# A graph network kernel: the relation layer's lookup stage moved into the second attention loop and the relation loop

### What is the reference?

```python
W = (W3 @ a)[:, 0]
w_src, w_dst, w_rel = W[:d], W[d:2*d], W[2*d:]
rel_e = rel_emb[etype]                        # 200 relations
score = h[src] @ w_src + h[dst] @ w_dst + rel_e @ w_rel
alpha = exp(leaky_relu(score))[:, None]
alpha = alpha / sum(alpha, axis=1)            # as the reference has it
msg   = (h[src] + rel_e) @ weight_neighbor * alpha
agg   = segment_sum(msg, dst)
```

### Which lines change?

The lookup stage goes. `W3 @ a` and the relation scores are computed in the first attention stage, before VectorE's loop, from loads that SyncE issues behind those of the first two batches. The relation score of every edge is looked up in the second attention loop (`C == 1`): one load of 512 KB, four passes over 128x2048 on ScalarE (distance and one-hot, twice), 32 small products and one reduction a batch. The destination score is looked up in the relation loop, one turn ahead: one load of 512 KB, one one-hot tile on VectorE, 16 small products, one reduction and one addition a turn. In the relation stage half of the sums is zeroed by ScalarE.

```diff
 # program: lookup_dst is gone; relation_steps(k, acc) follows the epilogue
+class RelationScores:            # first attention stage only (C > 1)
+    def load(self, sp):          # w3, a_row, relation rows, on SyncE when j == 1
+    def vector(self, dve, link): # before batches(dve, body)
+        dve.wait_ge(self.s_in, 16 * 4)
+        link(v.tensor_tensor(self.w3[:, :, :], self.w3[:, :, :], arow..., ALU.mult))
+        link(v.tensor_reduce(self.wv[:, :], self.w3[:, :, :], AX_X, ALU.add))
+        ...
+        link(v.tensor_reduce(k.srel[:, :], self.rel[:, :, :], AX_X, ALU.add))
 # gat_epilogue_2: the same lines are gone from VectorE, TensorE and SyncE
-                dve.wait_ge(s_in, 16 * 6)
-                link(v.tensor_tensor(w3[:, :, :], w3[:, :, :], arow..., ALU.mult))
-                ...
-                link(v.tensor_reduce(k.srel[:, :], rel[:, :, :], AX_X, ALU.add))
 # gat_layer, SyncE, second attention loop
+                    if C == 1 and exists(batch(q, r, -1)):
+                        load_types(j - 1)
+                def load_types(j):
+                    after(sp, s_away, 2 * j)
+                    src = k.elo_d[j * U:(j + 1) * U, :] ...
+                    sp.dma_start(elow[:, :], src...partition_broadcast(P)).then_inc(s_elow, 16)
 # gat_layer, ScalarE
+                def rel_away(b, x):
+                    act.wait_ge(s_elow, 16 * (j + 1))
+                    after(act, s_ehot, 2 * j + x)
+                    nc.scalar.activation(away[:, :], elow[:, :], ACT.Abs, scale=-1.0, bias=part2[:, x:x + 1])
+                def rel_hot(b, x):
+                    act.wait_ge(s_away, 2 * j + x + 1)
+                    after(act, s_rvals, j)
+                    nc.scalar.activation(ehot[:, x, :], away[:, :], ACT.Relu, scale=-1.0, bias=1.0)
+                        if C == 1 and exists(b):      # ahead of the scaling of row u
+                            if u == 5: rel_away(b, 0)
+                            if u == 7: rel_hot(b, 0)
+                            if u == 9: rel_away(b, 1)
+                            if u == 11: rel_hot(b, 1)
 # gat_layer, TensorE: 8 products ahead of each of the rows 11 to 14
+                        if C == 1 and 11 <= u <= 14 and exists(b):
+                            if u == 11:
+                                pe.wait_ge(s_ehot, 2 * number(b) + 2)
+                            for x in range(4 * (u - 11), 4 * (u - 10)):
+                                for y in range(2):
+                                    last = nc.tensor.matmul(pr[:, 3 * x:3 * x + 3], ehot[:, y, x * P:(x + 1) * P], rtab[:, y, :],
+                                                            start=(y == 0), stop=(y == 1))
 # gat_layer, VectorE: one reduction a batch, into k.rel_step
+                        if C == 1 and exists(before) and u == 2:
+                            rel_values(before)
 # relation_steps, SyncE (it had no work here)
+                def body(i):
+                    after(sp, s_dhot, i)
+                    src = k.dlo_d[i * U:(i + 1) * U, :] ...
+                    sp.dma_start(dlow[:, :], src...partition_broadcast(P)).then_inc(s_dlow, 16)
 # relation_steps, VectorE
-                nc.vector.memset(acc[:, :, :], 0.0).then_inc(s_zero, 1)
+                split_table(...)                      # table of destination scores
+                dst_hot(0)
+                nc.vector.memset(acc[:, 0:NB // 2, :], 0.0).then_inc(s_zero, 1)
+                dst_score(0); rest_of_score(0)
@@ in the loop
+                            if u == 2:  dst_hot(i + 1)        # dhot <- dlow == partition, 128x2048
+                            if u == 10: dst_score(i + 1)      # reduction of 128x48
+                            if u == 11: rest_of_score(i + 1)  # + k.rel_step
 # relation_steps, TensorE
+                        if more and 5 <= u <= 8:              # four products ahead of each of these rows
+                            dst_values(i + 1, 4 * (u - 5), 4 * (u - 4), blocks)
```

More of the change, by code:

```diff
@@ L153, in __init__ @@
         self.srel = sb(ctx, "srel", [P, 2])
+        self.w_score = sb(ctx, "w_score", [P, 2, 2])
+        self.rel_step = sb(ctx, "rel_score_by_step", [P, STEPS])
         self.node_s = sb(ctx, "node_s", [P, 2 * HEADS, NB])
@@ L720, in split_table @@
     link(nc.vector.tensor_copy(tab[2], rest))
[L723 to L807, removed]
@@ new lines, with __init__, zero, tensor @@
+class RelationScores:
+    def __init__(self, k, ctx):
+        self.k, sb = k, k.sb
+        self.w3, self.arow = sb(ctx, "w3", [P, 6, 3 * D]), sb(ctx, "a_row", [P, 3 * D])
+        self.wv, self.wb = sb(ctx, "w3_a", [P, 6]), sb(ctx, "w3_a_wide", [P, 2, P])
+        self.rel, self.wrow = sb(ctx, "rel_rows", [P, 2, D]), sb(ctx, "w_rel_row", [P, D])
+        self.wps = k.psum(ctx, "w_row_ps", [P, 2, P])
+        self.s_in, self.s_zero, self.s_wb, self.s_wp = (k.sem(n) for n in (
+            "relation_in", "rel_rows_zeroed", "w_wide", "w_row"))
+    def load(self, sp):
+        k = self.k
+        sp.dma_start(self.w3[:, :, :], k.a["L1_gnn_W3"].rearrange("(q p) n -> p q n", p=P)).then_inc(self.s_in, 16)
+        sp.dma_start(self.arow[:, :], k.a["L1_gnn_a"].rearrange("n o -> (n o)").partition_broadcast(P)).then_inc(self.s_in, 16)
+        sp.wait_ge(self.s_zero, 1)
+        sp.dma_start(self.rel[:, 0, :], k.a["L1_gnn_rel_emb"][0:P, :]).then_inc(self.s_in, 16)
+        sp.dma_start(self.rel[0:REL - P, 1, :], k.a["L1_gnn_rel_emb"][P:REL, :]).then_inc(self.s_in, 16)
+    def zero(self):
+        self.k.nc.vector.memset(self.rel[:, :, :], 0.0).then_inc(self.s_zero, 1)
+    def vector(self, dve, link):
+        k, v = self.k, self.k.nc.vector
+        dve.wait_ge(self.s_in, 16 * 4)
+        link(v.tensor_tensor(self.w3[:, :, :], self.w3[:, :, :], self.arow[:, :].unsqueeze(1).to_broadcast([P, 6, 3 * D]), ALU.mult))
+        link(v.tensor_reduce(self.wv[:, :], self.w3[:, :, :], AX_X, ALU.add))
+        for q in range(2):
+            v.tensor_copy(self.wb[:, q, :], self.wv[:, 4 + q:5 + q].to_broadcast([P, P])).then_inc(self.s_wb, 1)
+        link(v.tensor_copy(k.w_score[:, :, :], self.wv[:, 0:4].rearrange("p (m c) -> p c m", m=2)))
+        dve.wait_ge(self.s_wp, 1)
+        link(v.tensor_copy(self.wrow[:, :], self.wps[:, :, :].rearrange("p q n -> p (q n)")))
+        link(v.tensor_tensor(self.rel[:, :, :], self.rel[:, :, :], self.wrow[:, :].unsqueeze(1).to_broadcast([P, 2, D]), ALU.mult))
+        link(v.tensor_reduce(k.srel[:, :], self.rel[:, :, :], AX_X, ALU.add))
+    def tensor(self, pe):
+        pe.wait_ge(self.s_wb, 2)
+        for q in range(2):
+            last = self.k.nc.tensor.matmul(self.wps[:, q, :], self.wb[:, q, :], self.k.ident[:, :], start=True, stop=True)
+        last.then_inc(self.s_wp, 1)
@@ L914, in gat_layer @@
         pv = k.psum(ctx, "vals", [P, 512])
+        relation = RelationScores(k, ctx) if C > 1 else None
+        if C == 1:
+            elow, ehot = sb(ctx, "elow", [P, U * P], BF16), sb(ctx, "ehot", [P, 2, U * P], BF16)
+            away = sb(ctx, "rel_distance", [P, U * P], BF16)
+            rtab, rrest = sb(ctx, "rel_table", [P, 2, 3], BF16), sb(ctx, "rel_rest", [P, 2])
+            part2 = sb(ctx, "iota_part2", [P, 2])
+            pr = k.psum(ctx, "rel_vals", [P, 512])
+            s_elow, s_ehot, s_rvals, s_rel, s_away = (sem("et_in"), sem("et_hot"), sem("rel_values"), sem("rel_scores"),
+                                                      sem("rel_distance"))
         es_t, ends_t, carry_t = pa[0:K, 0:P], pa[0:1, P:P + 2 * K], pa[0:K, 3 * P:3 * P + 2]
@@ L956, in body @@
                         sp.dma_start(cut[h][c * U:(c + 1) * U, :, :], src.rearrange("d s e -> s d e")).then_inc(s_cut[h], 16)
+                    if C == 1 and exists(batch(q, r, -1)):
+                        load_types(j - 1)
+                    if relation is not None and isinstance(j, int) and j == 1:
+                        relation.load(sp)
+                def load_types(j):
+                    after(sp, s_away, 2 * j)
+                    src = k.elo_d[j * U:(j + 1) * U, :] if isinstance(j, int) else k.elo_d[bass.ds(j * U, U), :]
+                    sp.dma_start(elow[:, :], src.rearrange("s e -> (s e)").partition_broadcast(P)).then_inc(s_elow, 16)
                 batches(sp, body)
+                if C == 1:
+                    load_types(TURNS - 1)
             @block.gpsimd
@@ L983, in _ @@
                     hand((0, r))
+                def rel_away(b, x):
+                    j = number(b)
+                    act.wait_ge(s_elow, 16 * (j + 1))
+                    after(act, s_ehot, 2 * j + x)
+                    settled(act, k.passed)
+                    nc.scalar.activation(away[:, :], elow[:, :], ACT.Abs, scale=-1.0, bias=part2[:, x:x + 1]).then_inc(s_away, 1)
+                def rel_hot(b, x):
+                    j = number(b)
+                    act.wait_ge(s_away, 2 * j + x + 1)
+                    after(act, s_rvals, j)
+                    settled(act, k.passed)
```

(143 more changed lines are left out.)

10 lines of the change are left out of this document (removed).

### Where does the old version spend its time?

One profiled execution on the slowest core, in us unless ns is written; L12 is line 12 of the kernel. 1 busy time (PEld: TensorE's weight loads), 2 busy tenths in 40 slices (PEclk: granted clock), 3 DMA queues, 4 the chain that ended last, 5 costly groups with the idle time before them and its releaser, 6 DMA issues. The chain is left out here.

```text
span 4198.8 us, 79054 instructions
## 1 busy us (share of the span) xinstructions
PE 2847.1 (68%) x11878; PEld 1667.5 (40%) x11879; DVE 2934.4 (70%) x9405; ACT 2069.1 (49%) x7236; POOL 2424.9 (58%) x2516
## 2 busy tenths in 40 slices
PE   3667777777772566776777761856677777777775
PEld 1444444444441344454445430445222222222254
DVE  3477777777778676677767676556777777777745
ACT  0277887888871333333333330300566666666622
POOL 0277777777740377777777742000677777777700
PEclk8777776877776777667766675955799999999987
DMA  1544444444431344444444432277333333333321
GB/s 33 173 128 138 132 132 133 132 134 136 132 84 42 110 130 130 130 130 135 128 130 130 129 110 77 90 274 274 88 105 105 105 105 105 105 105 105 105 76 61
DMA packets 226596, 504.62 MB, mean 120 GB/s; under 512 B 63303, under 2 KB 118677, under 8 KB 226405
## 3 DMA queue, kind: packets, MB, share of 16 engines
q0 software_dynamic: 119808, 329.87, 28.6%
q1 hardware_dynamic: 99541, 166.43, 11.9%
q10 hardware_dynamic: 7056, 6.53, 0.5%
HBM read 469.46 MB, written 33.16 MB: 120 GB/s over the span
## 5 line engine op out<-in xcount | busy, mean ns | idle before, releaser
L971 POOL DMA_INDIRECT ring<-h_rows,idx x1664 | 1600.4, 962 | 842.7 <-issue 377.1
L1217 PE MATMUL sum<-ring,hot 128*128 128x264 f32 (+1 forms) x3328 | 1375.2, 554 | 32.9 <-issue 10.9
L1022 ACT ACTIVATE ring<-ring 128x64 f32<-128x64 f32 (+1 forms) x4160 | 1163.3, 364 | 0.1
L1621 POOL DMA_INDIRECT rows<-x_rows,idx x832 | 789.1, 948 | 645.9 <-SPq L1610 385.6
L1065 DVE TENSOR_TENSOR acc<-acc,sum 128x264 f32 (+1 forms) x1664 | 704.0, 423 | 442.2 <-PE sum L1217 418.3
L1733 PE MATMUL sum<-rows,hot 128*128 128x458 f32 x1664 | 791.3, 610 | 272.8 <-DVE hot L1690 265.7
L1217 PEld LDWEIGHTS sum<-ring,hot 128*128 128x128 f32 x3328 | 797.2, 266 | 241.9 <-issue 58.7
L1043 DVE TENSOR_SCALAR hot<-iota_row,dst_step 128x128 f32<-128x128 f32 x1664 | 509.2, 306 | 119.9 <-PE sum L1217 76.5
L1733 PEld LDWEIGHTS sum<-rows,hot 128*128 128x128 f32 x1664 | 273.7, 197 | 789.8 <-DVE hot L1690 504.5
L1699 DVE TENSOR_TENSOR acc<-acc,sum 128x458 f32 x832 | 523.6, 629 | 45.7 <-DVE acc L1699 22.0
L1637 ACT ACTIVATE distance<-iota_row,et_step 128x200 f32<-128x200 f32 x832 | 374.0, 450 | 26.5 <-issue 19.7
(11 more groups left out here) (271 smaller groups left out, 3085.5 us busy)
## 6 DMA issues: line engine op xcount, KB each, us to landing
dlow<-dst_local_by_step SPq DMA_DIRECT2D x156, 512.0 KB
ring<-h_rows,idx POOLq DMA_INDIRECT x1664
dlow<-relation_by_step SPq DMA_DIRECT2D x52, 512.0 KB
rows<-x_rows,idx POOLq DMA_INDIRECT x832, 2.8
h_rows<-hout ACTq DMA_DIRECT2D x49, 130.0 KB, 3.1
h_rows<-hout SPq DMA_DIRECT2D x49, 128.5 KB, 2.2
x_rows<-xin SPq DMA_DIRECT2D x49, 128.5 KB, 2.3
x_and_loop_rows<-x_all SPq DMA_DIRECT2D x7, 896.0 KB
```

The lines of the kernel that those rows point to most:

```text
L971: pool.indirect_dma_start(out=ring[:, r * U + u, 0:D + C], out_offset=None, in_=rows_d, in_offset=bass.IndirectOffsetOnAxis(ap=idx[:, r * ...
L1022: last = nc.scalar.activation(ring[:, slot, o], ring[:, slot, o], ACT.Copy, scale=ring[:, slot, D + c:D + c + 1])
L1217: nc.tensor.matmul(ps[u % 4][:, 0:W], hot[:, u, :], ring[:, r * U + u, :], start=True, stop=True).then_inc(s_mm, 1)
L1621: pool.indirect_dma_start(out=rows[:, u, 0:D + 1], out_offset=None, in_=k.x1_d, in_offset=bass.IndirectOffsetOnAxis(ap=idx[:, u:u + 1], ax ...
```

### How long did it take before?

| what | value |
|---|---|
| time, median of 3 runs | 4205.35 us (4197.16 to 4206.72) |
| profiled execution, its own time | 4200.56 us |
| its span | 4198.8 us |
| busy in the span: TensorE, VectorE, GpSimd, ScalarE | 68%, 70%, 58%, 49% |
| lookup stage, 2756 to 2947 us | TensorE 114.7 us, VectorE 114.3 us, ScalarE 0.6 us, GpSimd 0 us busy; clock 0.50; 283 GB/s |
| second attention loop, 700 us of it (1700 to 2400) | TensorE 514.3, VectorE 493.0, ScalarE 247.0, GpSimd 532.1 us busy; clock 0.70; 131 GB/s |
| first attention loop, 700 us of it (400 to 1100) | TensorE 515.6, VectorE 527.1, ScalarE 560.0, GpSimd 531.5 us busy; clock 0.74 |
| relation loop, 1000 us of it (3000 to 4000) | TensorE 758.6, VectorE 777.7, ScalarE 659.8, GpSimd 754.8 us busy; clock 0.96; 105 GB/s |
| relation product in the lookup stage (L804) | 1,664 of them, 111.9 us busy |
| one-hot tile of 128x2048 on VectorE (L769) | 746 ns each, 156 of them |
| scaling of rows on ScalarE (L1022) | 493 ns for 128x256, median 332 ns for all |

### What happened to the run time?

Run time went down by 4.5%.

The changed kernel takes 4015.64 us (median of 4 runs, 4012.9 to 4018.03) against 4204.36 us: a ratio of 0.9554, 95% interval 0.9537 to 0.957. That is 189 us less. The profiled execution has a span of 4011.1 us, 187.7 us less than before.

| stretch | before, us | after, us | difference |
|---|---|---|---|
| start to first gather of attention loop 1 | 172.7 | 173.1 | +0.4 |
| loop 1, first to last gather | 1050.2 | 1060.6 | +10.4 |
| to the first gather of loop 2 | 196.9 | 195.9 | -1.0 |
| loop 2, first to last gather | 1054.6 | 1055.0 | +0.4 |
| to the statistics of the second epilogue | 115.0 | 107.4 | -7.6 |

A forecast was written before the change was run, and what follows sets the result against it. The prediction took GpSimd's gathers to bound both loops that take over the lookup work, so most of it would fit in the other engines' idle time. Sum: 4205 - 213 + 35 = 4027 us, range 3985 to 4090 us.

The forecast's parts named there:

- gain of 213 us: Whole kernel: time saved by removing the lookup stage, moving the relation scores out of the epilogue and halving VectorE's zeroing.
- cost of 35 us: Whole kernel: time added by the moved work, 25 us in the second attention loop and 10 us in the relation loop.
- The stage itself: Lookup stage, first load to the relation loop's first gather: 194.7 us, all on the path between two barriers, goes.
- Both loops are bound by the gathers: Second attention and relation loops: GpSimd's gathers, one every 1.268 and 1.256 us, bind them, not the engines getting work.
- The relation scores leave the epilogue: Second epilogue: the relation scores, 13.6 us from 2575.4 to 2589.0 us, go.
- hide behind the ring: First attention stage: the moved relation scores hide behind the ring that GpSimd is filling; no cost was added.
- 25 us for the second attention loop: Second attention loop: added ScalarE passes and TensorE products nearly close the slack, costing 0.5 us a batch, 25 us in all.
- TensorE's wait of 2.2 us a batch: Second attention loop: TensorE's slack while waiting for the next batch's rows, 75.9/35 = 2.2 us, nearly closed by the products.
- The 32 products: Second attention loop: small products added to TensorE, about 2 to 3.5 us a batch.
- 10 us for longer gathers in the relation loop: Relation loop: gathers 12 ns slower, as beside the attention loop's one-hot tiles and loads; 832 x 12 ns = 10 us.
- The 5 us from zeroing in two halves: Relation loop's start: VectorE zeroes half as much, a gain of some 5 us.
- The way to the other side: Relation loop: TensorE's clock falls from 0.96 to 0.50 and TensorE sets the beat; about 4440 us; slower overall given 0.04.

### Why the prediction held, and where its steps missed

The prediction was 4027 us (3985 to 4090), a gain of 213 us less a cost of 35 us; 4015.6 us was measured. The main cause of the gain is that the lookup stage, which stood between two barriers, is gone: from the statistics of the second epilogue to the first gather of the relation loop the trace has 163.0 us instead of 358.0, 195.0 us less where the whole span is 187.7 us shorter. Its work went into loops whose beat GpSimd's gathers set, one in 1.26 us, and there it cost little.

- *The stage itself, 194.7 us from its first load to the relation loop's first gather.* Held: it took 195.0 us off.
- *Both loops are bound by the gathers.* Held. ScalarE's busy time in the second attention loop went from 247 to 500 us of 700, and the gathers took 1055.0 instead of 1054.6 us; with that lookup left out 1051.2 us. In the relation loop, with half of the gathers taken from GpSimd and made plain loads, the turn fell from 20.3 to 19.2 us in the mean, so the gathers were the limit, but barely: the run shows 1.1 us of room in 20.3.
- *The relation scores leave the epilogue, 13.6 us, and hide behind the ring in the first attention stage.* The first half held: that stretch lost 7.6 us, 13.6 us of scores less 6.0 us that the later end of the loop before it took back. The second half is the step that failed. The ring hides a delay of VectorE, but VectorE's multiplication of two SBUF tensors, 4.96 us, held up the gather beside it for 5.71 instead of 0.95 us, and gathers are what the loop cannot wait for. The first loop took 10.4 us more from first to last gather, 4.8 of it in this one gather; with the multiplication run five times, five gathers took 4.7 to 5.6 us each. With the multiplication run once and the reduction behind it five times, the same late start of VectorE, nothing was added: 1058.2 us from first to last gather, against 1060.6 us. The rest, 5.6 us, lies in other gathers of up to 1.7 us, 26 over 1.2 us against 11 before. All 26, and all 11, overlap a one-hot tile of 128x2048 on VectorE, of which this loop has one a batch before and after the change; how much the gather loses goes by when the two start (see the last section). What moved these starts stays open: the changed kernels had 24 to 33 such gathers.
- *25 us for the second attention loop.* Mis-sized: 6.4 us, 0.4 in the gathers and 6.0 behind them. I took TensorE's wait of 2.2 us a batch for the next rows as its whole room. That wait was still 2.2 us after, and TensorE had idled 5.4 us a batch in all (busy 514.3 of 700 us). The 32 products, estimated at 2 to 3.5 us a batch, have 1.5 us a batch in the records, and TensorE's busy time rose by 0.8 us a batch, to 542.7 us in 700, as the records overlap. What the work did was to let VectorE add the last sum 37 instead of 30 us after the last gather, paid once and not 52 times; with the relation lookup left out it was 32 us.
- *10 us for longer gathers in the relation loop.* Right in size: the mean went from 948 to 959 ns, 9.2 us in 832 gathers; with the destination lookup left out it was 949 ns, and the loop 10.7 us shorter, 8.4 of it in the gathers. It is not 12 ns on each: 17 gathers beside a one-hot tile took over 1.2 us, and most others were as before. The 5 us from zeroing in two halves came as well, as far as the trace tells: GpSimd's wait ahead of the 17th gather went from 7.5 to 2.7 us (0.3 to 2.8 us in the edited kernels that leave all gathers to GpSimd; no run had the zeroing alone put back), so that the loop is 4.4 us longer on balance.
- *The way to the other side, a lower TensorE clock in the relation loop.* It did not come: 0.96 before and after, with the small products in it.

The two misses had opposite signs, +10 us and -19 us. That the sum came within 11 us of the time is in part luck. How near the second loop now is to its edge shows with ScalarE's passes doubled: ScalarE sets the beat at 22.25 us a batch, and the kernel takes 103 us more.

### What carries over to other kernels?

Work that has a stage of its own between barriers may cost nothing in a loop that something else paces; look for the pacer's beat (here one gather in 1.26 us with 0.30 us between two, whatever released it), and price the moved work against the idle time of each engine per turn, taken from the busy time of a stretch and not from a sum of mean durations. Then ask what the moved work does to the pacer itself: here VectorE's instructions touched GpSimd's gathers, and that, not the engines' load, was most of the cost. An engine that lags within a ring is paid once, at the drain.

### What did the runs show of the hardware?

A gather of GpSimd (indirect DMA) is held up by some instructions of VectorE and not by others. Beside a multiplication of two fp32 tensors in SBUF (128x4608, 4.96 us) it took 4.6 to 5.7 us instead of 0.95; beside a reduction of the same size, one SBUF input, 0.95 us, and beside a zeroing of 10.84 us, no input, 0.95 us. A one-hot tile of bf16 (one SBUF input, 2048 columns in 0.75 us) can stretch a gather that meets it, here in the relation loop of the changed kernel:

```profile
2871.50 0.95 POOL L1634 DMA_INDIRECT rows<-x_rows,idx  x1 [0.30 <-issue]
...
2872.67 0.75 DVE L1674 TENSOR_SCALAR dhot<-dlow,iota_part 128x2048 bf16<-128x2048 bf16 x1
2872.76 1.48 POOL L1634 DMA_INDIRECT rows<-x_rows,idx  x1 [0.30 <-issue]
...
2874.54 0.95 POOL L1634 DMA_INDIRECT rows<-x_rows,idx  x1 [0.30 <-issue]
```

Over the loop, the 52 gathers that overlap such a tile took 1.11 us in the mean and the other 780 took 0.95. In this loop the length goes by which of the two starts first, and by how much. The 15 gathers that started 82 to 155 ns after their tile took 1.41 to 1.48 us and ended 0.81 to 0.82 us after it, and so did the gathers beside the multiplication after its end. The 34 that started within 20 ns of their tile took 0.95 us; three that had started 0.30 to 0.43 us before it took 1.17 to 1.30 us.

The Trainium skill, SBUF — State Buffer, section Who interferes with whom, says that VectorE and GpSimd share a pair of SBUF ports as an exclusive lock, and that `tensor_reduce` never contends on trn2: the trace agrees, 0.95 us. The same section has a `tensor_tensor` with two SBUF inputs contend with what GpSimd reads from SBUF, and infers that it does not hold up descriptor generation, which needs the write side; here it held up an indirect gather until 0.82 us after its own end, 5.62 us once and 4.68 to 4.69 us four times when run five times. For these gathers, whose indices lie in SBUF, the measurement decides; whether it is the reading of the indices that waits is not shown.
